# An attention and wave layer on one core: rotation tables, weights and x loaded span by span in the opening, first unit's maxima earlier, two spans turned on VectorE

### What is the reference?

```python
qkv = (layernorm(x) @ w_qkv).reshape(B, S, 3, 16, 16)
Q, K, V = apply_rope(qkv[:, :, 0]), apply_rope(qkv[:, :, 1]), qkv[:, :, 2]
attn = softmax(where(causal, einsum('bqhd,bkhd->bhqk', Q, K) * 0.25, -1e9))
x = x + einsum('bhqk,bkhd->bqhd', attn, V).reshape(B, S, 256) @ w_proj + b_proj
real = layernorm(x) @ cos(theta + theta_noise)
imag = layernorm(x) @ sin(phi + phi_noise)
out = x + sqrt(real * real + imag * imag)
```

### What does the change do?

Each span's pair of tables gets its own semaphore and is issued by SyncE behind the half swap of the span before. The load of block 2 and of block 3 of x now also follows the half swap of the span two before it. The value weights move behind the first `keep`, the other groups' query and key weights into one transfer behind the third `fetch`, the rows of ones behind the first `fetch`. The preferred time of the first unit's maxima goes from 0.56 to 1.0 unit ahead of their scores. The third span's rotation goes from VectorE to GpSimd.

```diff
@@ -71,7 +71,8 @@
 ANGLE_OPS = 10
 LOADS = 2 * SLOTS * 16
 
-ROPE_DVE = 3
+ROPE_DVE = 2
+URGENT = 1.0
 HELP = 5
 WARM = 10
 
@@ -190,9 +191,13 @@
         if u % 2 == 0:
             todo.append((first - V_LEAD, "v", u // 2, c))
     for u, t in SCORED:
-        todo.append((CLOCK[u, t] - MAX_LEAD, "max", u, t))
+        todo.append((CLOCK[u, t] - (MAX_LEAD if u else URGENT), "max", u, t))
         todo.append((CLOCK[u, t], "scores", u, t))
-    job(("tables",), "ACT", 1.8, -0.8, [("out", ("xt", 0, 1))], 6.0)
+    for c in range(1, SPANS):
+        job(("tables", c), "SP", 0.9, CLOCK[0, c - 1] - 1.05, [("rot", 0, c - 1)], 5.0)
+    job(("wv",), "SP", 0.8, -0.7, [("keep", 0, 0)], 3.0)
+    job(("wqk",), "SP", 0.5, -0.3, [("fetch", 0, 2)], 3.0)
+    job(("ones",), "SP", 0.9, -0.6, [("fetch", 0, 0)], 2.0)
     todo.append((TRIG_AT, "trig", 0, 0))
     for n, block in enumerate(FINISHED):
         b, t = block // SPANS, block % SPANS
@@ -202,7 +207,7 @@
         if kind == "x":
             n = u
             unit = GROUPS * (n // SPANS)
-            job(("xload", n), "SP", 0.45, at, [("xt", n - 2, 1)], (4.8, 9.5)[n] if n < 2 else 4.2)
+            job(("xload", n), "SP", 0.45, at, [("xt", n - 2, 1), ("rot", 0, n - 2) if n < SPANS else begun(at - SLACK)], (4.8, 9.5)[n] if n < 2 else 4.2)
             job(("stats", n), "DVE", 2.1, at, [("xload", n), ("apply", n - 2), *([("apply", 0)] if n == 1 else []), begun(at - SLACK)])
             job(("dev", n), "POOL", 2.0, at, [("stats", n), ("apply", n - 1)])
             job(("apply", n), "DVE", 1.4, at, [("dev", n)])
@@ -214,7 +219,7 @@
             n = SPANS * (u // GROUPS) + c
             ago, last = (PROJECTED[i - k] if i >= k else (-1, 0) for k in (2, 1))
             for k in range(KT):
-                job(("qk", u, c, k), "PE", 0.86, at - HOLD * k, [("out", ("xt", n, k)), before_qk, ("rope", *ago, 1), begun(at - SLACK)])
+                job(("qk", u, c, k), "PE", 0.86, at - HOLD * k, [("out", ("xt", n, k)), before_qk, ("rope", *ago, 1), begun(at - SLACK), *([("wqk",)] if u else [])])
                 before_qk = ("qk", u, c, k)
             with_bank(("qk", u, c, 0), ("qk", u, c, 1), "ACT", 2.0 if i < HELP else 0.5, at, [("rope", *ago, 1)])
             job(("rot", u, c), "SP", 1.2 if i < HELP else 2.4, at, [("out", ("qk", u, c, 1)), ("rope", *ago, 1)], 1.8)
@@ -222,7 +227,7 @@
                 after = [("out", ("qk", u, c, 1)), ("rope", u, c, n - 1), ("rope", *last, ROPE_OPS - 1)]
                 after += [("rot", u, c)] if n == 1 else []
                 after += [("keep", *ago)] if n == 3 else []
-                after += [("tables",)] if n == 0 and c else []
+                after += [("tables", c)] if n == 0 and c and u == 0 else []
                 if i < ROPE_DVE:
                     job(("rope", u, c, n), "DVE", 0.44 if n in (3, 5) else 0.69, at, after, 0.03 if n < ROPE_OPS - 1 else None)
                 else:
@@ -234,7 +239,7 @@
         elif kind == "v":
             n = SPANS * (u // 2) + c
             for j in range(SUB):
-                job(("v", u, c, j), "PE", 0.43, at - HOLD * (j > 0), [("out", ("xt", n, 1)), ("v", u, c, j - 1), ("qk", 2 * u, c, KT - 1), begun(at - SLACK)])
+                job(("v", u, c, j), "PE", 0.43, at - HOLD * (j > 0), [("out", ("xt", n, 1)), ("v", u, c, j - 1), ("qk", 2 * u, c, KT - 1), begun(at - SLACK), ("wv",)])
             with_bank(("v", u, c, 0), ("v", u, c, SUB - 1), "ACT", 0.5, at)
         elif kind == "max":
             items, done = maxima(c), 0
@@ -313,7 +318,7 @@
                 g = FIRST_STEP[u, t] + j
                 at, wide = UNITS * WORK[g] / WORK[-1], width(g)
                 for pair in range(2):
-                    job(("scores", g, pair), "PE", 0.01 + 2 * wide / 2400, at, [before_score, ("rows", u, t), ("exp", g - 1, pair)])
+                    job(("scores", g, pair), "PE", 0.01 + 2 * wide / 2400, at, [before_score, ("rows", u, t), ("exp", g - 1, pair), *([] if g else [("ones",)])])
                     before_score = ("scores", g, pair)
                     g4 = g - PROBS
                     job(("exp", g, pair), "ACT", 0.06 + 2 * wide / 1200, at, [before_score, ("values", g4 - g4 % VALUES)])
@@ -488,9 +493,9 @@
         ring = psum[4:4 + RING]
         out_bank = psum[7]
 
-        s_wqk = [sem(f"query_key_weights_loaded{n}") for n in range(3)]
+        s_wqk = [sem(f"query_key_weights_loaded{n}") for n in range(2)]
         s_wv = sem("value_weights_loaded")
-        s_tables = [sem(f"rotation_tables_loaded{n}") for n in range(2)]
+        s_tables = [sem(f"rotation_tables_loaded{n}") for n in range(SPANS)]
         s_corner = sem("diagonal_mask_loaded")
         s_ones = sem("ones_loaded")
         s_trig_in = sem("trig_loaded")
@@ -555,7 +560,7 @@
             if n == 0:
                 emptied(engine, ("qk", u, c, 1))
                 if i < FIRST * SPANS:
-                    engine.wait_ge(s_tables[min(c, 1)], 32)
+                    engine.wait_ge(s_tables[c], 32)
                 ins = ops.tensor_tensor(turned[:, :], raw[:, i % 2, :], cos_t[:, span], ALU.mult)
             elif n == 1:
                 engine.wait_ge(s_rot[i % 2], 64 * (i // 2 + 1))
@@ -592,6 +597,11 @@
                         filled(sp, ("xt", n - 2, KT - 1))
                     sp.dma_start(xin[:, n % 2, :, :], x_v[n]).then_inc(s_xin[n % 2], 16)
 
+                def load_tables(c):
+                    columns = slice(c * SPAN, (c + 1) * SPAN)
+                    sp.dma_start(cos_t[:, columns], cosines[:, columns]).then_inc(s_tables[c], 16)
+                    sp.dma_start(sin_t[:, columns], sines[:, columns]).then_inc(s_tables[c], 16)
+
                 def swap_halves(u, c):
                     i = PLACE[u, c]
                     emptied(sp, ("qk", u, c, 1))
@@ -722,14 +732,19 @@
                 sp.dma_start(ident[:, :], identity).then_inc(s_ident, 16)
                 sp.dma_start(wqk[:, 0, :, :], w_qk[0]).then_inc(s_wqk[0], 16)
                 load_block(1)
-                sp.dma_start(wv[:, :, :], w_v.rearrange("(k p) n -> p k n", p=P)).then_inc(s_wv, 16)
-                sp.dma_start(wqk[:, 1, :, :], w_qk[1]).then_inc(s_wqk[1], 16)
                 for name in ORDER["SP"]:
                     kind = name[0]
                     if kind == "xload" and name[1] >= 2:
                         load_block(name[1])
-                        if name[1] == SPANS:
-                            sp.dma_start(wqk[:, 2:GROUPS, :, :], w_qk[2:GROUPS].rearrange("g p k n -> p g k n")).then_inc(s_wqk[2], 16)
+                    elif kind == "tables":
+                        load_tables(name[1])
+                    elif kind == "wv":
+                        sp.dma_start(wv[:, :, :], w_v.rearrange("(k p) n -> p k n", p=P)).then_inc(s_wv, 16)
+                    elif kind == "wqk":
+                        sp.dma_start(wqk[:, 1:GROUPS, :, :], w_qk[1:GROUPS].rearrange("g p k n -> p g k n")).then_inc(s_wqk[1], 16)
+                    elif kind == "ones":
+                        for n in range(2):
+                            sp.dma_start(stack_k[n][SPLIT_ROWS:ROWS, :, :, :].rearrange("m c h n -> m (c h n)").bitcast(F32), ones).then_inc(s_ones, 16)
                     elif kind == "rot":
                         swap_halves(*name[1:])
                     elif kind == "keep":
@@ -837,7 +852,7 @@
                     if k == 0:
                         bank_of(item)
                         if u < GROUPS and c == 0:
-                            pe.wait_ge(s_wqk[min(u, 2)], 16)
+                            pe.wait_ge(s_wqk[min(u, 1)], 16)
                     mm = nc.tensor.matmul(ring[BANK[item]], wqk[:, u % GROUPS, k, :], x_t[:, k, c * SPAN:(c + 1) * SPAN],
                                           start=(k == 0), stop=(k == KT - 1), skip_group_check=True)
                     if k == KT - 1:
@@ -992,12 +1007,6 @@
                     for slot in range(SLOTS):
                         act.dma_start(*slot_copy(u, c, 1, slot)).then_inc(s_fetch[i % 2], 16)
 
-                def load_tables():
-                    act.dma_start(cos_t[:, SPAN:SEQ], cosines[:, SPAN:SEQ]).then_inc(s_tables[1], 16)
-                    act.dma_start(sin_t[:, SPAN:SEQ], sines[:, SPAN:SEQ]).then_inc(s_tables[1], 16)
-                    for n in range(2):
-                        act.dma_start(stack_k[n][SPLIT_ROWS:ROWS, :, :, :].rearrange("m c h n -> m (c h n)").bitcast(F32), ones).then_inc(s_ones, 16)
-
                 def exps(g, pair):
                     w0 = first_column(g)
                     act.wait_ge(s_scores, 2 * g + pair + 1)
@@ -1036,8 +1045,6 @@
                         exps(*name[1:])
                     elif name[0] == "fetch_k":
                         fetch_keys(*name[1:])
-                    elif name[0] == "tables":
-                        load_tables()
                     elif name[0] == "lift":
                         lift(*name[1:])
                     elif name[0] == "sin":
```

### What did one profiled run look like?

How to read it: one execution, slowest core, us unless ns; L and a number is a source line. 1 busy time by engine, 2 the same in 40 slices (tenths; PEclk the granted TensorE clock), 3 DMA queues, 4 the chain that set the end, 5 groups by cost and what they waited for, 6 DMA issues and landing times.

```text
span 2121.4 us, 37628 instructions
## 1 busy us (share of the span) xinstructions
PE 2031.8 (96%) x12894; PEld 863.0 (41%) x12894; DVE 1604.1 (76%) x2891; ACT 1283.9 (61%) x1619; POOL 850.8 (40%) x1233
## 2 busy tenths in 40 slices
PE   5899999999999999999999999999999999999987
PEld 3333443344433444344433444334543444433333
DVE  4887788977777777887777777798787777787724
ACT  1255667666575666656666666666667566576672
POOL 1624253344435343353443425344443534411332
PEclk8899999999999999999999999999999999999998
DMA  7511323131231312133231221322123131210131
GB/s 173 127 53 32 95 64 95 44 107 49 69 87 57 110 58 81 41 98 108 63 89 53 77 71 58 102 78 76 58 72 95 58 103 50 89 56 27 55 94 41
DMA packets 119981, 159.79 MB, mean 75 GB/s; under 512 B 30698, under 2 KB 82538, under 8 KB 119786
## 3 DMA queue, kind: packets, MB, share of 16 engines
q1 hardware_dynamic: 117620, 152.51, 24.4%
q10 hardware_dynamic: 2172, 4.89, 1.0%
HBM read 88.89 MB, written 50.85 MB: 66 GB/s over the span
## 4 chain that ended last, share of the span: by engine, by line
PE 74%; ACT 10%; DVE 6%; issue 6%; DMA 2%; POOL 1%; SPq 1%; DVEq 0%; POOLq 0%; ACTq 0%
PE banks L912 20%; PE banks L897 18%; PE banks L875 17%; ACT probs L1006 8%; PE banks L830 5%; PE banks L841 5%; DVE chunk_max L1153 3%; PE banks L873 3%; PE banks L793 2%; PE banks L857 2%; DMA rot<-raw 1%; SPq L617 1%; PE banks L782 1%; ACT L1006 1%; PE banks L775 1%
## 5 line engine op out<-in xcount | busy, mean ns | idle before, releaser
L1153 DVE TENSOR_REDUCE chunk_max<-banks 128x1 f32<-128x512 f32 (+3 forms) x2240 | 1396.8, 670 | 374.6 <-PE banks L875 360.5
L1006 ACT ACTIVATE probs<-banks 128x1024 f32<-128x1024 f32 (+3 forms) x1280 | 1069.4, 899 | 491.6 <-PE banks L897 375.0
L875 PE MATMUL banks<-stack_k,stack_q 96*128 96x512 bf16 (+3 forms) x2560 | 822.6, 352 | 14.0 <-DVE chunk_max L1153 9.7
L897 PE MATMUL banks<-stack_q,stack_k 99*128 99x512 bf16 (+3 forms) x2560 | 686.7, 350 | 18.5 <-ACT probs L1006 8.8
L912 PE MATMUL banks<-probs,v_one 128*17 128x512 f32 (+3 forms) x5120 | 525.9, 531 | 3.0 <-POOL probs L1293 1.0
L875 PEld LDWEIGHTS banks<-stack_k,stack_q 96*128 96x128 bf16 x2560 | 246.5, 98 | 342.3 <-DVE chunk_max L1153 124.4
L897 PEld LDWEIGHTS banks<-stack_q,stack_k 99*128 99x128 bf16 x2560 | 217.8, 98 | 287.3 <-ACT probs L1006 141.8
L1293 POOL TENSOR_SCALAR_AFFINE_SELECT probs<-probs 128x512 f32<-128x512 f32 x256 | 164.1, 644 | 389.0 <-ACT probs L1006 388.3
L912 PEld LDWEIGHTS banks<-probs,v_one 128*17 128x17 f32 x5120 | 120.4, 96 | 284.8 <-issue 219.2
L873 PE MATMUL banks<-diag_mask,ident_bf 128*128 128x128 bf16 x1024 | 202.7, 224 | 14.8 <-DVE chunk_max L1153 6.5
L873 PEld LDWEIGHTS banks<-diag_mask,ident_bf 128*128 128x128 bf16 x1024 | 99.2, 98 | 167.8 <-DVE chunk_max L1153 67.9
(11 more groups left out here) (133 smaller groups left out, 1133.7 us busy)
## 6 DMA issues: line engine op xcount, KB each, us to landing
split<-parts SPq DMA_DIRECT2D x64, 384.0 KB, 2.8
stack_q<-split SPq DMA_DIRECT2D x384, 64.0 KB, 2.2
stack_k<-split SPq DMA_DIRECT2D x354, 64.0 KB, 2.2
sums<-o_raw SPq DMA_DIRECT2D x64, 256.0 KB, 2.3
rot<-raw SPq DMA_DIRECT2D x246, 64.0 KB, 2.0
xin<-x SPq DMA_DIRECT2D x16, 512.0 KB, 4.7
heads_t<-sums SPq DMA_DIRECT2D x26, 256.0 KB
mid<-x SPq DMA_DIRECT2D x13, 512.0 KB, 4.1
```

Source lines behind the costliest of these rows:

```text
L875: mm = nc.tensor.matmul(bank[:, n * wide:(n + 1) * wide], stack_q[u % 2][0:SPLIT_ROWS, t, h + n, j * P:(j + 1) * P], stack_k[u % 2][0:SPLI ...
L897: mm = nc.tensor.matmul(scores_bank[h][:, w0:SPAN], stack_k[u % 2][0:ROWS, j // SUB, h, (j % SUB) * P:(j % SUB + 1) * P], stack_q[u % 2][0 ...
L1006: nc.scalar.activation(probs[:, g % PROBS, 2 * pair:2 * pair + 2, w0:SPAN], scores_pair[pair][:, :, w0:SPAN], ACT.Exp).then_inc(s_exp, 1)
L1153: nc.vector.tensor_reduce(to, bank[:, 0:count * wide].rearrange("p (h n) -> p h n", h=count), AX.X, ALU.max).then_inc(s_emptied["DVE"], 1)
```

### How long did it take before?

| what | value |
|---|---|
| median of three (lowest, highest) | 2124.63 us (2122.83, 2125.2) |
| the profiled execution's own time | 2123.4 us |
| its span | 2121.4 us |
| PE (TensorE) busy | 2031.8 us, 96% |
| DVE (VectorE) busy | 1604.1 us, 76% |
| ACT (ScalarE) busy | 1283.9 us, 61% |
| POOL (GpSimd) busy | 850.8 us, 40% |
| granted TensorE clock, mean | 0.985 |
| chain that ended last, PE's share | 74% |

### What did the forecast say?

TensorE, nearly always busy behind the opening, was taken as the bound. Swap (5 to 6 us), fetch (1 to 2) and maxima (some 6, partly hidden) start scores 10 to 14 us earlier; 9 kept gives 2115.5 us, range 2105 to 2127.

### What happened to the run time?

Run time stayed within half a per cent, down by 0.38%.

The changed kernel took 2115.76 us (median of 6 runs, 2113.15 to 2119.7) beside 2123.73 us for the kernel before (6 runs, 2119.89 to 2125.2). The ratio is 0.9962 with a 95% interval of 0.9946 to 0.9978: 8 us faster, by 0.38%. The profiled execution of the changed kernel was its slowest of the six (2119.7 us), so its trace shows less of the gain than the median does.

A forecast was written before the change was run, and what follows sets the result against it.

The forecast's parts named there:

- its two reasons: In the opening: first half swap shortened by moved loads, 5 to 6 us; VectorE's order, some 6 us for the first maxima.
- VectorE's freed queue: Third span's rotation on GpSimd no longer blocks the first maxima: some 6 us, part hidden by TensorE's other work.
- The half swap: First half swap, 10.37 us on the opening's chain, falls near 5 us or less without tables and x: 5 to 6 us.
- The fetch: Fetch behind the first store, 7.55 us on the opening's chain, has less traffic beside it: may give 1 to 2 us.
- The price on GpSimd: Slower rotation on GpSimd: about 3 us more for span 2, span 3 queued behind, covered by the first two spans' scores.
- the starvation of TensorE from 70 to 100 us: Late tables and x, spans in series on GpSimd, cost more than gained: near 2131 us; slower by over 0.2%, chance 0.15.
- the earlier start: First scores, at 72.43 us before, start 10 to 14 us earlier; not all reaches the end, 9 us taken.
- the change can only act in the first hundred microseconds: Behind the opening TensorE is nearly always busy, so time can only come out of its waits in the first hundred microseconds.

### Why the time was forecast well though neither of its two reasons worked as told

The forecast was 2115.5 us, 9 us faster, and the kernel took 2115.76, 8 us faster. The total was right, but neither of the two terms that it was added up from came about as told, so part of the hit is luck.

**The main cause.** The gain comes from the order in the opening: with the first unit's maxima in front, the third span's rotation leaves VectorE for GpSimd. With the maxima brought forward alone, the ratio to the kernel before was 1.0000 (0.9988 to 1.0012); with the third span moved to GpSimd as well, and no load touched, 0.9973 (0.9961 to 0.9986), in a kernel whose planned orders differ up to some 640 us. With the loads in both, the same move took the ratio from 0.9987 (0.9973 to 1.0) to 0.9966 (0.9952 to 0.9979); there every order behind the first hundred microseconds is the same, but the two intervals overlap a little. So it is worth 0.2 to 0.27%, 4 to 6 us of the 8. The forecast gave VectorE's freed queue some 6 us, because the rotation would no longer hold up the first maxima. The size fits, but not by that way: the first span's row maximum came at 61.36 us in the kernel before, at 53.56 us with the maxima brought forward and the rotation still on VectorE, and at 54.79 us with the rotation on GpSimd. The preferred time alone freed the first maxima, and moving the rotation did not bring them earlier. Brought forward, they hold up the rotation, and the third span is stored at 68.56 us instead of 57.09; on GpSimd it was stored at 61.70 us. The price is that GpSimd starts the split of the first maxima 2.3 us after they are there. How the earlier third span becomes 4 to 6 us at the end is not shown, and the rotation on GpSimd with the maxima at their old time was not run.

**The half swap: the step that failed.** The forecast took 5 to 6 us from a shorter first half swap, because 1.5 MB of tables would no longer share the DMA engines with it. The swap did fall, from 10.37 to 2.29 us, more than forecast, and the first maxima started at 35.64 us instead of 43.60. But the loads alone made the kernel slower, ratio 1.0019 (1.0007 to 1.0032). In that kernel the first maxima started 6.3 us earlier, and the third span's rotation, still on VectorE, stopped them: its own half swap took 6.25 us instead of 5.12 and reached VectorE at 52.50 us, where it had stood at 53.27, with the maxima waiting behind it, so that the first scores started at 71.59 us instead of 72.43. That explains why the shorter swap gained nothing; why the kernel became slower is open, as its planned orders also differ from those of the kernel before up to some 370 us. On top of the new order the loads may be worth 0.07 to 0.13%, less than these runs resolve. The Trainium skill, DMA: Bandwidth & Descriptors, section Issuing engines are not separate DMA queues, says that transfers started by different engines run on the same 16 DMA engines and interleave. The trace agrees: the swap, issued by SyncE and ScalarE, took 10.37 us beside tables from ScalarE's queue and blocks of x from SyncE's, and 2.29 us with these issued behind it.

**The fetch.** The forecast hoped for 1 to 2 us from the fetch behind the first store, which it put at 7.55 us. That figure is the landing of the second span's store, which SyncE issued at 37.19 us, behind the first store at 30.06:

```profile
30.06 0.38 SPq L608 DMA_DIRECT2D split<-parts  x1
...
37.19 0.42 SPq L608 DMA_DIRECT2D split<-parts  x1
```

The slowest transfer of the first fetch took 6.8 us in the kernel before, 7.0 in the changed one, at a DMA share of 0.87, and 8.8 with the loads alone. The tables and x that were moved off the swap run beside it, and nothing was gained there.

**The price on GpSimd.** The forecast took 3 us more for the third span. It was stored at 59.45 us instead of 57.09, 2.4 us later, and the fourth 2.8 us later; the starvation of TensorE from 70 to 100 us, feared as the way to a slower kernel, did not come (28.2 us of work there, 27.4 before). The Trainium skill, GPSIMD Engine Reference, section Engine selection, puts an operation with two inputs at about half VectorE's speed on GpSimd. The trace agrees, 1.27 us against 0.69, and still the slower engine was the better place, as it had little else to do.

**How much of the earlier start is kept.** The first scores were forecast 10 to 14 us earlier; they started 14.4 us earlier and the first exponential 13.4, so that came out, at its upper end. Keeping 9 us of it was a guess without a measurement, and that it came near the 8 us measured is luck, as the start is not the quantity that pays. With the maxima alone the first exponential came 11.2 us earlier, and no time was gained; with TensorE's waits filled by spare products 4.4 us earlier, and none was gained; with the order alone only 1.7 us earlier, and the ratio was 0.9973. Nor does a single trace show what is kept: the seventh row maximum, at 220.48 us in the kernel before, came 4.8 us earlier in the changed kernel, 4.9 with the maxima alone, which gained nothing, and 4.7 with the loads alone (215.82 us), which was slower.

**What the forecast left out.** It said that the change can only act in the first hundred microseconds. The change also holds back all later blocks of x, which takes 1 MB out of the opening and reorders the three later batch boundaries. Alone, together with a later load of the last two groups' weights, this gave 0.9975 (0.9962 to 0.9988); on top of the rest nothing (0.9966 without it, 0.9962 with it). Why the parts overlap like this is not settled, and so the share of each in the 8 us isn't either. The wait ahead of the first maxima shortened from 5.17 to 3.01 us in one trace, which fits a relief of the same DMA engines, but that was only read and not tried.

### What carries over to other kernels?

Where engines work through fixed lists, look in an opening for the engine that two chains both pass, here VectorE with maxima and rotation: giving one chain to an idle, slower engine was worth more than shortening a transfer ahead of it. A transfer made faster by moving others away is a gain only if what stands next in the fixed order can use the time; here a rotation that came hardly earlier stood in front of the maxima. And the start of the main work is a poor measure of an opening: here an earlier start by 11.2 us was worth nothing, and one by 1.7 us went with the gain.

### What did the runs show of the hardware?

The granted clock and the time go together between runs of one kernel: among 35 runs of the kernel before, those at a mean clock of 0.982 took 2126.8 to 2131.1 us, and those at 0.989 to 0.991 took 2117.4 to 2120.9. Yet holding the clock up by filling TensorE's waits (0.987 to 0.992 over the runs, 1.00 instead of 0.70 from 20 to 60 us) left the time at a ratio of 1.0 (0.9987 to 1.0013), while in that stretch the maxima waited for VectorE at either speed (3.00 us before, 2.40 filled). And with the order alone the kernel was 0.27% faster at the same mean clock over the runs, 0.986 in both. One trace is a weak witness here: the 35 runs of the kernel before lie between 2117.43 and 2131.13 us, wider than the whole effect, so what counts above are the ratios.
